# Running counts per tile on VectorE, and three small rank products on TensorE in place of six

## The edit

VectorE no longer sums the four tiles of a batch in one reduction and adds that to a running count. It keeps a count ahead of each tile, prior (128 x 4 x 8), by four additions in a row, the last of which writes the first tile of the next batch's buffer. TensorE multiplies all of prior by ones in one product, in place of one product of the running count and three of the chosen tiles. The ranks now wait for three additions of their own batch, where they waited for the count of the batch before.

```diff
--- before.py
+++ after.py
@@ -151,8 +151,7 @@
         score = sb("score", [P, NT, E])
         best = sb("best", [P, NT])
         chosen = [sb(f"chosen{i}", [P, NT, E], BF16) for i in range(2)]
-        seen = [sb(f"seen{i}", [P, E], BF16) for i in range(2)]
-        added = sb("added", [P, E])
+        prior = [sb(f"prior{i}", [P, NT, E], BF16) for i in range(2)]
         place = sb("place", [P, NT, E])
         slot_i = [sb(f"slot_i{i}", [P, NT], I32) for i in range(2)]
 
@@ -507,16 +506,11 @@
                 q = b % 2
                 pe.wait_ge(s_gate, GATE * (b + 1))
                 if b >= 1:
-                    pe.wait_ge(s_seen, 2 * b)
                     pe.wait_ge(s_slot, 2 * b - 1)
-                r = rank_ps.rearrange("p (t e) -> p t e", t=NT)
+                pe.wait_ge(s_seen, NT * b + NT - 1)
                 pe.matmul(rank_ps, before_b[:], flat(chosen[q][:]), start=True, stop=False)
                 pe.matmul(rank_ps, ones_b[0:1, :], region_b[0:1, :], start=False, stop=False)
-                pe.matmul(r, ones_b[:], seen[q][:].unsqueeze(1).to_broadcast([P, NT, E]), start=False, stop=False)
-                for t in range(NT - 1):
-                    m = pe.matmul(r[:, t + 1:, :], ones_b[:],
-                                  chosen[q][:, t:t + 1, :].to_broadcast([P, NT - 1 - t, E]),
-                                  start=False, stop=(t == NT - 2))
+                m = pe.matmul(rank_ps, ones_b[:], flat(prior[q][:]), start=False, stop=True)
                 m.then_inc(s_rank, 1)
 
             def steps(parts):
@@ -557,9 +551,9 @@
             with pe.Else():
                 first_batch([0, 1])
 
-            pe.wait_ge(s_seen, 2 * B)
+            pe.wait_ge(s_seen, NT * B)
             pe.wait_ge(s_slot, 2 * B)
-            pe.matmul(total_ps, ones_b[:], seen[B % 2][:], start=True, stop=True).then_inc(s_total, 1)
+            pe.matmul(total_ps, ones_b[:], prior[B % 2][:, 0, :], start=True, stop=True).then_inc(s_total, 1)
 
 
             pe.wait_ge(s_table, TABLE)
@@ -813,20 +807,18 @@
                 if b >= 2:
                     dve.wait_ge(s_slot, 2 * (b - 1))
                     dve.wait_ge(s_rank, b - 1)
-                    dve.wait_ge(s_seen, 2 * (b - 1))
                 dve.tensor_tensor(chosen[b % 2][:], score[:], best[:].unsqueeze(2).to_broadcast([P, NT, E]),
                                   ALU.is_equal).then_inc(s_gate, 1)
 
             def count_chosen(b):
                 dve.wait_ge(s_gate, GATE * (b + 1))
-                if b >= 1:
-                    dve.wait_ge(s_seen, 2 * b)
-                dve.tensor_reduce(added[:], chosen[b % 2][:].rearrange("p t e -> p e t"), AX_X,
-                                  ALU.add).then_inc(s_seen, 1)
-                dve.wait_ge(s_seen, 2 * b + 1)
-                if b >= 1:
-                    dve.wait_ge(s_rank, b)
-                dve.tensor_tensor(seen[(b + 1) % 2][:], seen[b % 2][:], added[:], ALU.add).then_inc(s_seen, 1)
+                for t in range(NT):
+                    following = prior[b % 2][:, t + 1, :] if t + 1 < NT else prior[(b + 1) % 2][:, 0, :]
+                    if t + 1 == NT and b >= 1:
+                        dve.wait_ge(s_rank, b)
+                    if NT * b + t >= 1:
+                        dve.wait_ge(s_seen, NT * b + t)
+                    dve.tensor_tensor(following, prior[b % 2][:, t, :], chosen[b % 2][:, t, :], ALU.add).then_inc(s_seen, 1)
 
             def shift2(b):
                 halves = x1[b % X1S][:].rearrange("p (h u) n -> p h u n", h=2)
@@ -1024,7 +1016,7 @@
             pool.tensor_copy(region_b[:], flat(region_i[:])).then_inc(s_const, 1)
             pool.tensor_copy(order[:], order_i[:]).then_inc(s_const, 1)
             pool.iota(token_no[:], [[P, T // P]], base=0, channel_multiplier=1).then_inc(s_const, 1)
-            pool.memset(seen[0][:], 0.0).then_inc(s_zero, 1)
+            pool.memset(prior[0][:, 0, :], 0.0).then_inc(s_zero, 1)
             for i in range(X1S):
                 pool.memset(x1[i][:, :, GX:], 0.0).then_inc(s_const, 1)
             pool.wait_ge(s_const, CONSTS)
```

## The computation

```python
x = x + gnn(layernorm(x), adj, W, b)          # x: (16, 512, 256)
xf = layernorm(x).reshape(8192, 256)
idx = argmax(xf @ Wg + bg, axis=-1)           # one of 8 experts for each token
for e in range(8):
    y = relu(xf @ W1[e] + b1[e]) @ W2[e] + b2[e]
    out = where((idx == e)[:, None], y, out)
return x + out
```

## The kernel as it stood

| | us |
|---|---|
| median of 3 runs | 463.42 (462.21 to 464.21) |
| profiled execution, own time | 463.86 |
| its span | 462.1 |
| TensorE busy in the span | 433.1 (94%) |
| VectorE busy in the span | 325.0 (70%) |
| GpSimd busy in the span | 322.1 (70%) |
| step from 140.79 to 151.54: length | 10.75 |
| TensorE busy in it | 10.75 |
| VectorE busy in it | 9.27 |
| GpSimd busy in it | 9.18 |

### Its profile

The page is one execution under the profiler, slowest core; times in us unless marked ns, Lnnn a source line. Parts: engine busy times, 40 slices in busy tenths (PEclk is TensorE's granted clock), DMA queues, the critical chain, the costliest instruction groups (busy, mean ns, idle before and its releaser), DMA issues.

```text
span 462.1 us, 12320 instructions
## 1 busy us (share of the span) xinstructions
PE 433.1 (94%) x3484; PEld 417.6 (90%) x3485; DVE 325.0 (70%) x821; ACT 250.7 (54%) x607; POOL 322.1 (70%) x358
## 2 busy tenths in 40 slices
PE   9899989999999999859999999999999999999991
PEld 5699989999999999749999989999999999899990
DVE  4859879988888887642687767757667778476550
ACT  5844334454454443012776667666666667566660
POOL 3275588888888888663577777777757776677662
PEclk9999989999999999978999999999999999999996
DMA  7952444434454411122645435234353343122110
GB/s 240 366 184 91 139 137 139 138 138 146 170 171 168 150 60 47 59 86 80 185 130 167 151 108 194 80 121 138 92 169 89 110 134 103 51 84 68 44 45 1
DMA packets 40204, 57.48 MB, mean 124 GB/s; under 512 B 4718, under 2 KB 28910, under 8 KB 40176
## 3 DMA queue, kind: packets, MB, share of 16 engines
q1 hardware_dynamic: 28464, 33.90, 23.4%
q0 software_dynamic: 6624, 16.92, 10.1%
q10 hardware_dynamic: 5088, 6.30, 4.2%
HBM read 38.07 MB, written 20.35 MB: 126 GB/s over the span
## 4 chain that ended last, share of the span: by engine, by line
PE 32%; POOL 27%; issue 14%; DMA 13%; DVE 5%; POOLq 5%; SPq 2%; ACT 1%; DVEq 0%; ACTq 0%
PE ao_ps L502 11%; DMA rt<-expert_rows 10%; POOL res L1119 9%; PE pi_ps L481 9%; PE pj_ps L481 8%; POOL out L1099 6%; POOL hl_ L1114 4%; POOL tok_early L1124 4%; POOL expert_rows L1067 2%; DVE y L992 2%; PE ao_ps L498 2%; POOLq L1111 1%; DMA xt<-x_t 1%; PE zt_ps L403 1%; POOLq L1119 1%
## 5 line engine op out<-in xcount | busy, mean ns | idle before, releaser
L1099 POOL DMA_INDIRECT out<-y,tok x72 | 75.6, 1050 | 62.5 <-DVE y L992 50.6
L1067 POOL DMA_INDIRECT expert_rows<-x,slot_i x64 | 69.8, 1091 | 24.3 <-issue 20.9
L731 ACT ACTIVATE hr<-pj_ps,b_t 128x256 f32<-128x256 f32 x72 | 34.3, 476 | 71.7 <-PE pj_ps L583 68.2
L633 ACT ACTIVATE mj_h<-pj_ps,rs 128x264 fp32r<-128x264 f32 x64 | 30.8, 483 | 72.4 <-PE pj_ps L481 66.4
L982 DVE TENSOR_TENSOR hl_<-hr,hh 128x256 fp32r<-128x256 f32 x108 | 46.1, 427 | 28.0 <-ACT hh L734 24.9
L502 PE MATMUL ao_ps<-mj_l,adj_h 128*128 128x264 f32 x256 | 65.2, 285 | 0.0
L502 PE MATMUL ao_ps<-mj_h,adj_h 128*128 128x264 f32 x256 | 65.2, 285 | 0.0
L1059 POOL TENSOR_TENSOR x<-xin,mi 128x528 f32<-128x528 f32 x32 | 44.8, 1400 | 10.2 <-ACT xin L644 10.0
L502 PEld LDWEIGHTS ao_ps<-mj_h,adj_h 128*128 128x128 f32 x256 | 48.4, 189 | 0.0
L502 PEld LDWEIGHTS ao_ps<-mj_l,adj_h 128*128 128x128 f32 x256 | 48.3, 189 | 0.0
L598 PE MATMUL ao_ps<-ew_h,hh 128*128 128x256 f32 x152 | 45.6, 300 | 1.7 <-POOL hl_ L1114 1.2
(11 more groups left out here) (184 smaller groups left out, 1422.0 us busy)
## 6 DMA issues: line engine op xcount, KB each, us to landing
rt<-expert_rows SPq DMA_DIRECT2D x38, 260.0 KB
xt<-x_t SPq DMA_DIRECT2D x16, 512.0 KB, 4.8
xin<-x SPq DMA_DIRECT2D x16, 512.0 KB, 3.6
stage<-L_ffn_W ACTq DMA_DIRECT2D x12, 512.0 KB, 4.3
expert_rows<-filling SPq DMA_DIRECT2D x8, 260.0 KB, 3.3
stage<-L_ffn_W SPq DMA_DIRECT2D x4, 512.0 KB, 7.1
out<-y,tok POOLq DMA_INDIRECT x72
stage<-adj_t SPq DMA_DIRECT2D x2, 512.0 KB, 7.8
```

Of the source, the lines that this page charges most:

```text
L633: act.activation(mj_h[b % 2][:, t, :], pj_ps[t % 2][:, 0:GX], ACT.Identity, scale=rs1[b % 2][:, t:t + 1]).then_inc(s_mjh, 1)
L731: act.activation(hr[:, c, :], h_ps[c], ACT.Relu, bias=b1_t[:, bass.ds(e * KH + c, 1)]).then_inc(s_hr, 1)
L1067: pool.indirect_dma_start(out=rows, out_offset=bass.IndirectOffsetOnAxis(ap=slot_i[b % 2][:, t:t + 1].bitcast(U32), axis=0), in_=x1[b % X1 ...
L1099: pool.indirect_dma_start(out=out_rows, out_offset=bass.IndirectOffsetOnAxis(ap=tokens.bitcast(U32), axis=0), in_=values, in_offset=None, ...
```

## Timing with the edit

The kernel now needs 0.84% more time.

The changed kernel takes 467.23 us (median of 6 runs, 466.04 to 467.47), the kernel before 463.29 us beside it: a ratio of 1.0084, with a 95% interval of 1.0062 to 1.0106. It is slower by 3.9 us. The profiled execution took 467.47 us, with a span of 465.7 us, where the span before was 462.1.

A forecast was written before the change was run, and what follows sets the result against it. It took TensorE as the bound in the middle batches, busy all 10.75 us of a step. Its terms, -1.1 + 0.25 + 0.33, sum to about -0.5 us, giving 462.9 us, in a range of 461.2 to 464.9 us.

The forecast's parts named there:

- TensorE sets the middle steps: Middle batches: TensorE is the bound, busy for all 10.75 us of a step.
- the three cut products save 0.08 us a batch: Ranks on TensorE: four products take about 0.11 us, one about 0.03; about 1.1 us saved over 14 batches.
- the count gets 0.4 us longer on VectorE: VectorE's count: a reduce and an add become four dependent adds, about 0.35 us more, 0.4 with gaps.
- the middle steps absorb this: Middle steps: the longer count costs nothing, since VectorE waits 7.7 us in ten steps for the aggregation.
- a wait of the first ranks for their counts: First batch: ranks follow the choice at once, so TensorE may wait some 0.25 us for the counts.
- 0.33 us for the tail: Last batch but one: no slack, so the added 0.4 us shows, less 0.08 saved in the ranks.
- The way to a slower kernel that it named: Every step: late additions and low parts make TensorE wait, 0.4 us on 14 steps, about 468 us; slower by over 0.5%: 0.11.

## Afterwards

### Why the prediction was wrong

The main cause of the loss: VectorE's longer count pushes its 1.2 us subtraction for xt_lo (the low part of the next batch's x) later, so that it blocks GpSimd's fourth scatter of each step for longer (1.75 us in place of 1.38). GpSimd's round, the time that its own work of one step takes with its fixed gaps, grows from 10.49 to 10.87 us and is now the longest, above TensorE's 10.68. From the ranks of the third batch to the first scatter of the thirteenth the changed kernel takes 117.39 us. With one small addition and one small shift moved behind the subtraction, and the same work, it takes 115.21, so the collision costs 2.2 us. The kernel before takes 116.04. Single traces can be 1 us apart here: a kernel whose code is that of the changed one up to the tail took 116.44 us, and one with three spare products on TensorE 117.46.

Two smaller parts are waits for the count itself: 0.67 us at the ranks of the third batch, and 0.4 us in the tail of the first stage. The profiled run has 1.1 us more in that tail, in which TensorE's clock was lower. That isn't shown to come from the change.

- The prediction said that TensorE sets the middle steps and that the three cut products save 0.08 us a batch. The size was right: the products take 0.04 us in place of 0.11, and in a kernel whose collision was eased by moving the last addition behind the subtraction a step took 10.68 us, where it was 10.755 before. But in the changed kernel a regular step takes 10.87 us, for TensorE is no longer what it waits for.
- It said that the count gets 0.4 us longer on VectorE. It did: 0.88 us to the next operation, where it was 0.40.
- It said that the middle steps absorb this, since VectorE waits there 7.7 us in ten steps for the aggregation. This is the step that failed. It asked whether VectorE had the time and not what VectorE blocks while it is late. GpSimd was busy for 9.18 us of a 10.75 us step, there were gaps of 0.30 us between its scatters besides, and the fourth scatter was already at 1.38 us where the others took 0.97. With a product of 0.20 us a step moved from GpSimd to ScalarE, the steps fell from 10.87 to 10.67 us, with the scatters as long as in the changed kernel. With three spare products on TensorE in place of those that the change cut, they took 10.90. So neither VectorE's total nor TensorE's work is the bound there, but GpSimd's round.
- It gave 0.25 us for a wait of the first ranks for their counts. The trace has 0.19 us of idle time there. The same wait comes again at the ranks of the third batch, for which the prediction had no term: TensorE idles 2.15 us there, up to the count, where it idled 1.48, up to the choice, and the ranks follow the choice 0.67 us later than before.
- It gave 0.33 us for the tail. The direct part was right: the addition of x1 that TensorE waits for starts 0.42 us later against the choice ahead of it (2.80 us later in the trace, the choice 2.38). The trace has 1.1 us more, from TensorE's clock: its last aggregation and the fillers took 5.57 us in place of 4.48, with granted clocks of 0.64 and 0.50 from 194 to 198 and from 198 to 202, where they had been 0.57 and 1.00. Three other kernels with the same four additions there and the same idle time of 2.27 or 2.28 us ahead took 3.10, 4.37 and 4.41 us, so the clock isn't shown to follow from the change. With the count of that batch moved behind the addition, the idle time fell to 1.43 us, and the kernel took 464.97 us beside 462.53.
- The way to a slower kernel that it named, 468 us with TensorE waiting in every step because VectorE's outputs come late, came near in time, by another way: the steps lost 0.12 us each and not 0.4, and through GpSimd.

With both moves at once, in the middle steps and in the tail, and nothing left out of the change, the kernel ran at 462.90 us beside 463.28 for the kernel before, which can't be told apart (ratio 1.0021, 0.9989 to 1.0053). Three of its ten runs took 466.6 to 466.8 us all the same, and why stays open.

### What to carry to other kernels

Compare the rounds of all engines in a step, each with its fixed gaps and with what others block in it, before saying that a delay is absorbed: here the engine with 0.26 us to spare (10.49 in a step of 10.75) was neither the one that the change made busier nor the one that set the step. An instruction that takes longer than others of its kind and size (1.38 us beside 0.97) can be a collision with another engine, and its length moves with the order of the work on the other engine. A small operation that an engine can do later, such as an addition that only the next batch needs, belongs behind the operation that others collide with.

### What the runs showed of the hardware

An indirect scatter issued by GpSimd that starts while VectorE subtracts one 128x1024 float32 tile in SBUF from another ends 0.84 us after that subtraction, in three kernels (141.78 after 140.94, 154.99 after 154.15, 153.63 after 152.79). The earlier in the subtraction it starts, the longer it takes: 1.38 us when it started 0.67 us in, 1.75 at 0.31, in place of 0.97. In the other direction VectorE's 128x4 operation took 1.09 us in place of 0.17 when it started within GpSimd's addition of 1.33 us.

TensorE's granted clock differed between kernels at the same place, after the same idle time of 2.27 us: 1.00 from 194 to 202 us in one, 0.64 and then 0.50 in another, and the last aggregation with its sixteen fillers took 3.10 and 5.57 us.
